# Each 1 MB adjacency chunk of the first graph layer fetched as two transfers of 512 KB

**Profiler page.** The page is one execution under the profiler, slowest core; times in us unless marked ns, Lnnn a source line. Parts: engine busy times, 40 slices in busy tenths (PEclk is TensorE's granted clock), DMA queues, the critical chain, the costliest instruction groups (busy, mean ns, idle before and its releaser), DMA issues.

```text
span 1426.3 us, 76133 instructions
## 1 busy us (share of the span) xinstructions
PE 1291.4 (91%) x31947; PEld 1130.3 (79%) x31947; DVE 1251.5 (88%) x2317; ACT 1027.2 (72%) x2035; POOL 31.4 (2%) x75
## 2 busy tenths in 40 slices
PE   3858899999999999999999999889799999999996
PEld 2647688788788888887888887776699989999895
DVE  7777799999999999999999998647799999999896
ACT  4755576676666677767767676658689989999895
POOL 2200000000000000000000000012000000000000
PEclk9988999999999999999999999999899999999998
DMA  6658899999999999999999999431234244334432
GB/s 245 229 208 295 299 348 359 384 362 371 380 362 365 367 368 383 375 368 381 375 363 379 359 372 343 189 127 38 54 107 113 86 121 121 109 90 122 112 86 70
DMA packets 104072, 363.20 MB, mean 255 GB/s; under 512 B 11504, under 2 KB 36336, under 8 KB 70128
## 3 DMA queue, kind: packets, MB, share of 16 engines
q1 hardware_dynamic: 103920, 361.02, 70.8%
HBM read 319.03 MB, written 41.94 MB: 253 GB/s over the span
## 4 chain that ended last, share of the span: by engine, by line
PE 49%; DMA 18%; DVE 13%; issue 12%; ACT 5%; SPq 1%; DVEq 1%; ACTq 0%; POOL 0%; POOLq 0%
DMA arena<-in_adjB 17%; PE ps L867 16%; PE ps L854 10%; PE ps L758 5%; DVE arena L1461 4%; PE ps L726 3%; PE ps L752 3%; PE ps L779 3%; DVE arena L1436 2%; PE ps L753 2%; DVE mx L1470 2%; PE ps L714 2%; ACT arena L1116 2%; PE ps L655 1%; PE ps L657 1%
## 5 line engine op out<-in xcount | busy, mean ns | idle before, releaser
L779 PE MATMUL ps<-arena 128*128 128x129 f32 x2048 | 247.8, 279 | 5.5 <-issue 5.5
L1102 ACT ACTIVATE arena<-ps 128x512 f32<-128x512 f32 x256 | 153.2, 598 | 130.2 <-PE ps L726 130.0
L867 PE MATMUL ps<-arena 128*128 128x129 f32 x2048 | 245.2, 278 | 1.8 <-issue 1.8
L779 PEld LDWEIGHTS ps<-arena 128*128 128x128 f32 x2048 | 239.4, 195 | 5.7 <-issue 5.7
L867 PEld LDWEIGHTS ps<-arena 128*128 128x128 f32 x2048 | 236.9, 194 | 1.9 <-issue 1.9
L1436 DVE TENSOR_SCALAR arena<-arena 128x2048 fp8e4<-128x2048 int32 x192 | 235.1, 1225 | 3.6 <-PE ps L741 2.1
L1677 DVE TENSOR_SCALAR arena<-arena 128x128 f32<-128x128 f32 x768 | 202.9, 347 | 25.9 <-issue 15.1
L1096 ACT ACTIVATE arena<-ps 128x512 f16<-128x512 f32 x256 | 153.8, 601 | 57.8 <-PE ps L714 57.4
L758 PEld LDWEIGHTS ps<-arena 128*128 128x128 f16 x2048 | 137.4, 99 | 63.6 <-issue 4.2
L1470 DVE TENSOR_REDUCE mx<-ps 128x1 f32<-128x1024 f32 x128 | 155.9, 1218 | 32.3 <-PE ps L758 32.0
L1125 ACT ACTIVATE arena<-arena 128x2048 fp8e4<-128x2048 int32 x64 | 122.3, 1911 | 81.1 <-DMA arena<-in_adjB 81.1
(11 more groups left out here) (165 smaller groups left out, 1451.2 us busy)
## 6 DMA issues: line engine op xcount, KB each, us to landing
arena<-in_adjB SPq DMA_DIRECT2D x256, 1024.0 KB, 7.3
sel_pick<-arena SPq DMA_DIRECT2D x64, 256.0 KB, 9.6
sel<-arena SPq DMA_DIRECT2D x64, 256.0 KB, 9.5
arena<-sel_pick SPq DMA_DIRECT2D x64, 256.0 KB, 3.8
arena<-sel SPq DMA_DIRECT2D x64, 256.0 KB, 2.8
arena<-in_xB SPq DMA_DIRECT2D x4, 1024.0 KB, 8.1
x_t<-in_x SPq DMA_DIRECT2D x64, 64.0 KB, 8.0
x_mid<-y_t SPq DMA_DIRECT2D x64, 64.0 KB, 8.3
```

Source lines behind the costliest of these rows:

```text
L779: last = nc.tensor.matmul(pv_ps, p_T[:, s * P:(s + 1) * P], v_sel[:, b, s, :], start=False, stop=(s == SB - 1), skip_group_check=True)
L867: last = nc.tensor.matmul(xv_ps[b], w_msk[:, b, s, :], x1_sel[:, b, s, 0:VW], start=False, stop=(s == SB - 1), skip_group_check=True)
```

**Old kernel.**

| what | before |
| --- | --- |
| time, median of 3 | 1425.34 us (1421.55 to 1430.0) |
| profiled execution | 1428.04 us, span 1426.3 us |
| PE, DVE, ACT busy over the span | 1291.4 us (91%), 1251.5 us (88%), 1027.2 us (72%) |
| DMA packets, bytes | 104072, 363.20 MB |
| adjacency loads | 256 of 1024 KB, 7.3 us from issue to landing (median) |
| chain that ended last | PE 49%; DMA 18%, of which adjacency 17%; DVE 13%; issue 12% |
| SyncE waits for VectorE's conversion, 400 to 800 us | 231.2 us, 92 times |

**Task.**

```python
def _L0_gnn_ref(h, adj, Ws, Wt, Wc):
    Whs = h @ Ws                       # 128 -> 64
    Wht = h @ Wt
    e = jnp.einsum('nh,mh->nm', Whs, Wht)
    z = jnp.where(adj > 0, e, NEG)
    alpha = jax.nn.softmax(z, axis=-1)
    return alpha @ (h @ Wc)            # 128 -> 128
def _L1_gnn_ref(h, adj, W, a):
    Wh = h @ W
    e = jax.nn.leaky_relu((Wh @ a1)[:, None] + (Wh @ a2)[None, :], negative_slope=0.2)
    attention = jax.nn.softmax(jnp.where(adj > 0, e, NEG_INF), axis=1)
    return jax.nn.elu(attention @ Wh)
...
h = jnp.maximum(_layernorm(x, axis=-1), 0.0)
x = x + _L0_gnn_ref(h, adj, L0_gnn_Ws, L0_gnn_Wt, L0_gnn_Wc)
h = jnp.maximum(_layernorm(x, axis=-1), 0.0)
x = x + _L1_gnn_ref(h, adj, L1_gnn_W, L1_gnn_a)
return x
```

**Modification.** Each chunk's load becomes two, of eight of its 16 blocks each, with the same semaphore; each adds 16, so the two conversions wait for 32 per tile.

```diff
                 rows = adjB[bass.ds(t, 1), c, :, :, :].rearrange("o p b n -> p (o b) n")
-                sp.dma_start(adj_st[:, c, :, :], rows).then_inc(adj_in[c], 16)
+                for h in range(2):
+                    half = slice(h * QCH // 2, (h + 1) * QCH // 2)
+                    sp.dma_start(adj_st[:, c, half, :], rows[:, half, :]).then_inc(adj_in[c], 16)
...
-                act.wait_ge(adj_in[3], t * 16 + 16)
+                act.wait_ge(adj_in[3], t * 32 + 32)
...
-                dve.wait_ge(adj_in[c], t * 16 + 16)
+                dve.wait_ge(adj_in[c], t * 32 + 32)
```

**Outcome.** The kernel now needs 1.4% more time.

The changed kernel takes 1443.79 us (median of 4, 1440.98 to 1445.87) beside 1423.44 us for the kernel before (1417.12 to 1430.0): a ratio of 1.014, with a 95% interval of 1.0113 to 1.0167. That is about 20 us slower; set against a margin of 2% it still counts as the same, though the interval is clear of 1. The ratios in this document are of the fast runs, and can differ from the quotient of the two medians beside them, by 1% at most. The profiled execution took 1445.87 us, with a span of 1444.1 us.

The account below looks back on a forecast made before the run. The prediction took the adjacency transfer to bound the kernel between 110 and 900 us; 4 KB packets and issues added nothing, completion packets some 10 us over the kernel before, giving 1434 us, range 1405 to 1490.

Parts of the forecast that it names:

- Bound by the transfer: Between 110 and 900 us the adjacency transfer bounds the kernel: 16 DMA engines at a share of 1.00, 371 GB/s.
- A 4 KB packet is no dearer than half an 8 KB one: Adjacency loads: a 4 KB packet costs about 135 ns, an 8 KB one about 308 ns, so splitting packets adds nothing.
- dear case: Adjacency loads: 180 ns per 4 KB packet, 1.7 us more per tile, 100 us in all; given a small weight.
- The completion packets: Four more transfers per tile bring 64 completion packets at 40 ns: 0.16 us per tile, some 10 us over 60 tiles.
- The issues off the path: SyncE issues four more instructions per tile, at no cost, because transfers queue.
- The change moves the same bytes: Adjacency loads: bytes unchanged, each partition's 8 KB row becomes two of 4 KB, so only the packet price is in question.

**Why the prediction was right and where it failed.**

**The main cause.** The kernel became 20 us (1.4%) slower because each transfer of 512 KB now reads the memory in pieces of 4 KB at a pitch of 8 KB (from the start of one piece to the start of the next), and the DMA engines, full all through layer 0, move the adjacency more slowly in this order. With the same two transfers per chunk, the same 140,936 packets and the same issues, but the two halves stored apart so that each transfer reads 512 KB in one piece, the kernel took 1421.78 us, and 373 GB/s instead of 365 (362 when the change was run again) from 400 to 800 us. A tile moves 4 MB of adjacency, 0.5 MB of stores and two times 64 KB, 4.85 MB in all: 13.0 us at 373 GB/s, 13.3 at 365 and 13.4 at 362. Over 60 tiles that is an estimate of 17 to 24 us, which holds the measured loss of about 22 us against that kernel.

**Bound by the transfer: right.** The prediction took layer 0 to be bound by the DMA queue, which was full at 371 GB/s before. The engines stayed full in every layout that was tried (a share of 0.99 to 1.02 from 400 to 800 us), and the time went with the rate: 376 GB/s and 1420.37 us with a pitch of 32 KB, 373 and 1421.78 with the halves apart, 371 and 1424 before, 362 and 1445 to 1448 with a pitch of 8 or 16 KB, 360 and 1456 with 8 KB and the skipped pieces in another chunk. A rate from this stretch of one trace is good to a few GB/s: a pitch of 12 KB shows 367, close to the change's 365, yet took 1428.41 us; from 110 to 890 us it moved 361 GB/s and the change 356. ScalarE's wait for the last chunk went the same way, 38.0 us at 376 GB/s, 45.2 at 371, 58.2 at 360.

**A 4 KB packet is no dearer than half an 8 KB one: right.** The prediction read 135 ns for the small one from a few microseconds of layer 1, completion packets included, and 308 ns for the large one from 16 to 23 us. With one transfer per chunk and all its data in 4 KB packets, the kernel took 1425.57 us, a ratio of 1.0012. The prediction's dear case, a line drawn through the prices of 2 KB and 8 KB packets, which gave 100 us more, is refuted.

**The completion packets, 0.16 us per tile and 10 us in all: wrong.** The change adds 64 small packets per tile that mark the end of transfers, and the prediction put each at 40 ns, a third of a 2 KB packet, a share that no row gave. This was the only term of the predicted loss. The kernel with each half contiguous has all 64 of them, and was no slower than the one before (ratio 0.9974, 0.9953 to 0.9994), where the term would have cost 0.7%. It is nil in this kernel as far as could be measured. The direction came out as forecast, for a reason that was not the true one.

**The issues off the path: right in effect.** The prediction held that SyncE's four more issues per tile would cost nothing because transfers queue. The trace shows the last load of a tile starting about 1 us later behind VectorE's conversion, because three issues stand before it and not one, and SyncE's part of the chain grew from 1% to 3%. The kernel with contiguous halves has the same three issues and the same 3% and loses nothing. That last load of the changed kernel then took 8.92 us from issue to landing, where 512 KB at 365 GB/s are 1.4 us (an estimate), so most of the time it stood behind transfers issued earlier, and a later issue is hidden in that.

**The missing term.** "The change moves the same bytes" left out that it moves them in another order: before, one transfer read 1 MB from end to end, and after, each of the two reads every other 4 KB. The sum had no term for this, and the measured loss goes with it. The loss of 20 us is twice the 10 us forecast. That it fell inside the range of 1405 to 1490 us is luck: the only larger loss that the prediction named was a price of 4 KB packets, which the runs refute, and the order of reading stood nowhere in it. The largest chance, 0.45, was on slower; with a margin of 2%, a loss of 1.4% is the same, which had 0.33.

**What stays open.** The dependence on the pitch is shown, the mechanism is not. Pitches of 8 KB (1445.13 us, and 1456.0 when the skipped pieces belong to another chunk) and 16 KB (1447.53) cost; 12 KB (1428.41, with room for 0.5%), 32 KB (1420.37) and no gap (1421.78) don't. The theory that any power of two costs, and a wider one more, predicted 1460 us or more for 32 KB and is refuted. How addresses fall on the parts of the memory would have to be known, and no trace shows it. The kernels also differ in how the transfers in flight lie to each other, which was varied in one of them only, and in the size of the array at 12 KB; where the array begins in memory was not varied. The Trainium skill, "DMA: Bandwidth & Descriptors", section "Latency and other measured facts", tells of copies between tensors in memory whose rate falls at row pitches of 512 KiB and more that are powers of two, calls aliasing of memory channels an unverified inference, and says that 4 KiB of padding restored the rate. These runs agree that the pitch matters and that 12 KB, which is 8 KB with 4 KB of padding, is free within 0.5%; they show a small loss at far smaller pitches (8 and 16 KB), and none at 32 KB, for which the measurement stands.

**What to carry to other kernels.**

When a transfer from memory is cut and the DMA engines are full, ask what each part reads, not only how many packets and issues there are: here the cut by itself was free (1421.78 us against 1424), and skipping every other 4 KB cost 1.4%. If a layout can be chosen, store each transfer's bytes in one piece, or try another pitch; that changes the array and the addresses alone, and is a good experiment, since the count and the order of instructions stay. Three issues instead of one ahead of the last load cost nothing here, as the queue was never empty, though the chain of waits ran through them.

**What the runs showed of the hardware.**

- Transfers of 512 KB in pieces of 4 KB are slower at a pitch of 8 or 16 KB: from 110 to 890 us the kernels with these moved 353 to 356 GB/s, against 362 for the kernel before and 364 for contiguous halves. At 12 KB it was 361 and at 32 KB 367.
- Two transfers of 64 partitions each are much slower than two of 128 partitions and half the row: the rate fell to 240 GB/s with the engines at a share of 1.02, a load took 15.3 us to land where one of the same 512 KB in the changed kernel took 6.7, and the kernel took 1851.92 us. Each of them read 512 KB in one piece, in packets of 8 KB, so neither the packets nor the order of reading explains it. The Trainium skill, "SBUF — State Buffer", section "Door 1: The DMA port swizzle", says that a DMA's rate depends on how many of the 16 ports its partitions reach, and by its table partitions 0 to 63 reach only every other one. The lower rate is in line with that; the two transfers always took partitions 0 to 63 and 64 to 127, so no run parts the ports from the mere count of partitions.
- A transfer of 64 B from memory to memory ahead of each chunk cost (1712.25 - 1424) / 256 = 1.1 us each on average, in a queue that was full; the last adjacency load was issued at 1179.7 us instead of 895.0, so the loss is all in layer 0. It came as 32 packets, 16 beside the 16 completions, and the DMA engines were busy for a share of 1.00 at 269 GB/s. The chunk behind it took 13.4 us to land instead of 7.3. The 64 more completion packets per tile of the cut loads cost nothing that could be measured, so it is not the count of small packets alone; whether the small data pieces, the one address that all of them read or the write to memory was dear was not separated.
